# A graph attention pass on one core: the 0/1 query matrices are kept in HBM after the first layer, two products are summed in one matmul, and two scalings move to GpSimd

## The chip, the cores and the metric

The kernel runs on one core of one Trainium2 chip (trn2). The metric is the device time of one launch in microseconds, all parts of the program together. The work is done in fp32.

## What is computed

The program is a whole two-block graph network over 3125 nodes and 50000 edges, sorted by an integer key. What the change touches is the message passing of the second block, three layers of this:

```
def _message_passing(h, src, tgt, et, Wq, bq, Wk, bk, Wv, bv, Ee, Wo, bo, n_nodes):
    Q = (h @ Wq.T + bq).reshape(-1, H, DH)          # H = 4 heads, DH = 64
    K = (h @ Wk.T + bk).reshape(-1, H, DH)
    V = (h @ Wv.T + bv).reshape(-1, H, DH)
    scores = jnp.einsum('ehd,egd->ehg', Q[src], K[tgt]) / jnp.sqrt(jnp.float32(DH))
    attn = jax.nn.softmax(scores, axis=-1)
    msg = jnp.einsum('ehg,egd->ehd', attn, V[tgt]).reshape(-1, HID)
    msg = msg + Ee[et]
    proj = msg @ Wo.T + bo
    return jax.ops.segment_sum(proj, src, num_segments=n_nodes)
```

For every edge, each of the four query heads of the source attends over the four key heads of the target, and the messages are summed by source node. Softmax over four heads is unchanged when the last key is subtracted from the others, and the weights sum to one, so the kernel stores, per node, three key differences, three value differences and the last value itself: KV = 2 x 3 x 64 + 64 = 448 floats. A message is then (sum over three heads h of weight x value difference) + last value, and the last value (64 wide) is added to all four query heads later, after the sum over edges.

## The kernel before, in words

Edges are sorted by source and cut into 392 tiles of 128 edges. `attend1` (line 2150) runs once per layer. One **step** handles two tiles, so a layer has EP = 196 steps, and four tiles (two steps) make a **group**: 98 groups per layer. Each engine runs its own loop over the steps, eight unrolled steps to a turn (`ring_steps`), and the loops are held together by counting semaphores: `e.done(engine, "name", n)` waits until the mark "name" has been set for item n. Each engine works on a different step at the same time; offsets such as LOOK = 1, WEIGH = 3, ADD = 5, KEEP = 6, STORE = 7 say how many steps ahead or behind it is.

What one step n does, by engine:

- **SP** (the queue of the sync engine, which only issues DMAs): `fetch`, once per group, loads 4 columns of target indices (`pick`, line 2187) and broadcasts 512 ranks to all partitions (`spread`, line 2189, behind a wait on the mark "shown", two groups back); `window`, every step, reads two row numbers into a register and loads two 128 x 256 query windows (`qw`, lines 2195 and 2196); `store`, every step, writes the 256 x 320 sums out (line 2201).
- **GpSimd** (POOL): `ask` issues two indirect DMAs that gather the 448-float rows of the targets into `kv` (line 2223), behind a wait on "totalled"; `weigh` multiplies the third value difference by its four weights, 128 x 512 (line 2232).
- **VectorE** (DVE): `show`, once per group, compares `spread` with the partition number and makes four 128 x 128 matrices of zeros and ones, `here` (line 2315). Column e of such a matrix has a one in the row of edge e's query. `pair` multiplies every query head with every key difference (128 x 1536, line 2330), `score` sums over the 64 (line 2336), `match` makes the matrices `same` that sum edges of one source (line 2320), and once per group a softmax runs in small steps (lines 2348, 2352, 2359, 2361, 2365), its exponential on ScalarE (line 2297). The loop body is in the order show, pair, maximum, centre, score, match (odd steps), sum, reciprocal, weights.
- **TensorE** (PE): `look` picks the queries of the edges with `here` (line 2254); `total` sums over edges with `same`: the last value, 64 columns, in one product of its own (line 2265), and three products of 256 columns accumulated (line 2267). An fp32 matmul shows as two instructions in the trace.
- **ScalarE** (ACT): `weigh` scales the first two value differences, 4 query heads x 2 heads x 2 tiles = 16 instructions of 128 x 64 a step (line 2285); it copies the sums out of PSUM (line 2305).

`node_pass` between the layers gathers the sums, adds the last value (the 64 columns behind the 256) to the four heads (line 2675), transposes them (line 2531), and makes the rows of the next layer. The matrices `here` depend on the order of the edges alone and are the same in all three layers; before the change each layer makes them anew.

Of the kernel before, what the change touches and what calls it, by code (L numbers as in the profile page):

```python
# [18 lines left out]
F32 = mybir.dt.float32  # L19
BF16 = mybir.dt.bfloat16  # L20
I32 = mybir.dt.int32
ALU = mybir.AluOpType
# [4 lines left out]
P = 128  # L27
# [2121 lines left out]
def attend1(nc, g, l):  # L2149

    o = g.o1
    FETCH, WINDOW, ASK, SHOW, LOOK, WEIGH, ADD, KEEP, STORE = 6, 3, 3, 2, 1, 3, 5, 6, 7
    with Room(nc, f"at{l}") as r:
# [11 lines left out]
        wv = r.sbuf("wv", [P, 4, 2, G1, D])  # L2165
# [9 lines left out]
                 {"pick": 4, "kv": RING, "qw": 4, "spread": 2, "new": 2})  # L2175
        passed, passed_sp, set_up = r.sem("passed"), r.sem("passed_sp"), r.sem("set_up")
        with nc.Block() as block:

            @block.sync
            def _(sp):  # L2180
                def fetch(n, i, b):
# [6 lines left out]
                    e.done(sp, "shown", four(i, b, FETCH), 2, passed_sp)  # L2188
                    sp.dma_start(spread[:, c // 2 % 2, :], to_all(o.ranks[ds(first_tile * P, 4 * P)], 4 * P)).then_inc(e.dmas["spread"][c // 2 % 2], 16)
# [13 lines left out]
                def step(n, i, b):  # L2203
                    if exists(n, FETCH, EP) and (b + FETCH) % 2 == 0:
                        fetch(n, i, b)
                    if exists(n, WINDOW, EP):
                        window(n, i, b)
                    if exists(n, -STORE, EP):
                        store(n, i, b)

                ring_steps(sp, step, EP, FETCH, STORE)
                for c in range(2):
                    sp.wait_ge(e.dmas["new"][c], EP // 2 * 16)

            @block.gpsimd
            def _(pool):
                def ask(n, i, b):
# [4 lines left out]
                    for t in range(2):  # L2222
                        pool.indirect_dma_start(out=kv[:, c, t, :], out_offset=None, in_=g.kvrows[:, :],  # L2223
# [3 lines left out]
                def weigh(n, i, b):  # L2227
# [4 lines left out]
                    pool.tensor_tensor(wv[:, c % 4, :, G1 - 1, :].rearrange("p t (s d) -> p t s d", d=DG),  # L2232
# [13 lines left out]
            def _(pe):  # L2246
                def look(n, i, b):
                    c, turn = at(i, b, LOOK, RING)
                    e.done(pe, "shown", four(i, b, LOOK))
                    pe.wait_ge(e.dmas["qw"][c % 4], at(i, b, LOOK, 4)[1] * 32 + 32)  # L2250
                    e.done(pe, "paired", n + LOOK, 2)
                    for t in range(2):
                        k = c % 2 * 2 + t
                        mm = pe.matmul(pq[c % 2][:, t, :], here[:, c // 2 % 2, k * P:(k + 1) * P], qw[:, c % 4, t, :], start=True, stop=True)  # L2254
                    mm.then_inc(e["looked"], 1)

                def total(n, i, b):
# [1127 lines left out]
```

## Time and profile before

| | us |
|---|---|
| median of 3 runs | 6731.18 (6727.03 to 6736.40) |
| the profiled execution | 6730.91 |
| its span in the trace | 6729.1 |
| first, second, third attention pass, about | 2839 to 3752, 3937 to 4850, 5036 to 5950 |
| PE, DVE, ACT, POOL busy over the span | 4938.0, 4665.2, 3716.0, 3035.8 |

### The profile page before, as it was taken

Reading aid. Unit: us, or ns where it says so; the run is one execution under the profiler, and the core shown is the slowest. Engines: PE = TensorE matmul, PEld = TensorE weight load, DVE = VectorE, ACT = ScalarE, POOL = GpSimd, SP = SyncE. Lnnn points to the kernel's source line nnn. Section 1 sums busy time; section 2 is a strip of 40 time slices with the busy share of each in tenths; the row PEclk is TensorE's granted clock in tenths of the full one; section 3 lists DMA queues with packets and bytes.
Section 4 is the critical chain, followed back from the end, with each engine's and each line's share of the span. In section 5 each row is a group of like instructions: output and inputs, shape, how many; then the busy total and the mean of one; then the engine's idle time right before and its main releaser. Section 6 shows DMA issues by size and latency. Waiting matters only on the chain. (4 is left out here: it accounts for less than half of the span.)

```text
span 6729.1 us, 105786 instructions
## 1 busy us (share of the span) xinstructions
PE 4938.0 (73%) x21591; PEld 3825.1 (57%) x21591; DVE 4665.2 (69%) x7999; ACT 3716.0 (55%) x12626; POOL 3035.8 (45%) x3027
## 2 busy tenths in 40 slices
PE   0104654898970799689999779999878999977747
PEld 0003343555650688477777557777647777755536
DVE  5733388567764333499999579999759999954444
ACT  0002166233320233199999459999829999953223
POOL 0144677555533000266666446666546666640000
PEclk9998876789885899899999889999989999988779
DMA  2211211788861000288888458888648888840000
GB/s 78 66 54 44 81 39 20 221 239 243 252 200 43 29 0 0 98 246 262 263 262 263 134 178 263 261 264 262 209 115 250 261 264 262 263 128 8 3 16 19
DMA packets 758521, 1036.62 MB, mean 154 GB/s; under 512 B 160849, under 2 KB 615878, under 8 KB 758110
## 3 DMA queue, kind: packets, MB, share of 16 engines
q1 hardware_dynamic: 575938, 589.96, 29.0%
q0 software_dynamic: 129056, 389.87, 20.7%
q10 hardware_dynamic: 53312, 54.60, 2.3%
q14 instruction: 162, 1.33, 0.1%
q8 instruction: 53, 0.87, 0.1%
HBM read 720.59 MB, written 311.85 MB: 153 GB/s over the span
## 5 line engine op out<-in xcount | busy, mean ns | idle before, releaser
L2285 ACT ACTIVATE at_wv<-at_kv,at_att 128x64 f32<-128x64 f32 x9408 | 2337.2, 344 | 6.7 <-DVE at_att L2365 6.7
L2267 PE MATMUL at_pm<-at_wv,at_same 128*128 128x256 f32 x7056 | 1785.6, 389 | 0.0
L2223 POOL DMA_INDIRECT at_kv<-kvrows,at_pick x1176 | 1135.8, 966 | 910.8 <-PE at_pm L2267 635.1
L2267 PEld LDWEIGHTS at_pm<-at_wv,at_same 128*128 128x128 f32 x7056 | 1254.9, 191 | 121.5
L2330 DVE TENSOR_TENSOR at_qk<-at_pq,at_kv 128x1536 f32<-128x1536 f32 x588 | 1031.4, 1754 | 15.0 <-PE at_pq L2254 14.8
L2336 DVE TENSOR_REDUCE at_own<-at_qk 128x24 f32<-128x1536 f32 x588 | 1032.5, 1756 | 10.3
L2254 PE MATMUL at_pq<-at_qw,at_here 128*128 128x256 f32 x2352 | 624.5, 389 | 94.0 <-DMA at_qw<-places 66.9
L2265 PEld LDWEIGHTS at_pm<-at_kv,at_same 128*128 128x128 f32 x2352 | 401.1, 190 | 469.3 <-issue 199.6
L2232 POOL TENSOR_TENSOR at_wv<-at_kv,at_att 128x512 f32<-128x512 f32 x588 | 623.5, 1061 | 50.1 <-DVE at_att L2365 38.5
L2265 PE MATMUL at_pm<-at_kv,at_same 128*128 128x64 f32 x2352 | 437.7, 268 | 218.8 <-ACT at_new L2305 212.8
L2254 PEld LDWEIGHTS at_pq<-at_qw,at_here 128*128 128x128 f32 x2352 | 455.0, 195 | 171.1 <-issue 105.9
L850 POOL DMA_INDIRECT first_rec<-recs,first_o_pick x392 | 398.5, 1017 | 149.7 <-issue 121.0
L2305 ACT ACTIVATE at_new<-at_pm 128x640 f32<-128x640 f32 x588 | 405.7, 691 | 16.7 <-PE at_pm L2267 15.6
L1586 ACT ACTIVATE ga_enc<-ga_penc 128x512 f32<-128x512 f32 x196 | 117.0, 597 | 414.4 <-PE ga_penc L1517 413.1
L2499 POOL DMA_INDIRECT places<-en_qo,g_o_spot x26 | 25.3, 971 | 653.6 <-DVE en_kvo L2707 649.7
L1497 POOL DMA_INDIRECT g_u<-table,ga_ids x200 | 214.8, 1074 | 187.3 <-DMA ga_ids<-first_o_pick 101.6
L1527 PE MATMUL ga_pq<-g_ut,ga_here 128*128 128x264 f32 x784 | 249.6, 448 | 64.4 <-issue 40.8
L1497 POOL DMA_INDIRECT g_ut<-table,ga_ids x192 | 206.4, 1075 | 160.7 <-DMA ga_ids<-first_o_pick 80.9
L1553 PE MATMUL ga_pm<-ga_prod,g_u 128*128 128x272 f32 x784 | 253.3, 450 | 6.4 <-ACT ga_new L1581 4.6
L2067 ACT ACTIVATE ex_h<-ex_p,ex_b 128x256 f32<-128x256 f32 x312 | 128.7, 466 | 223.1 <-PE ex_p L2004 223.1
L1517 PE MATMUL ga_penc<-ga_ew,ga_attr 33*128 33x256 f32 x784 | 250.9, 446 | 0.4 <-DVE ga_attr L1657 0.4
L1527 PEld LDWEIGHTS ga_pq<-g_ut,ga_here 128*128 128x128 f32 x784 | 166.2, 221 | 129.0 <-issue 55.0
(645 smaller groups left out, 7960.6 us busy)
## 6 DMA issues: line engine op xcount, KB each, us to landing
o_sums<-at_new SPq DMA_DIRECT2D x588, 320.0 KB
at_qw<-places SPq DMA_DIRECT2D x1176, 128.0 KB
at_spread<-o_ranks SPq DMA_DIRECT2D x294, 256.0 KB
o_sums<-ga_new ACTq DMA_DIRECT2D x196, 272.0 KB
g_ut<-places SPq DMA_DIRECT2D x392, 132.0 KB
ga_spread<-o_ranks SPq DMA_DIRECT2D x98, 256.0 KB
at_kv<-kvrows,at_pick POOLq DMA_INDIRECT x1176
kvrows<-np_kvo SPq DMA_DIRECT2D x26, 448.0 KB, 2.6
```

The lines of the kernel that those rows point to most:

```text
L850: pool.indirect_dma_start(out=g.rec[:, t, :], out_offset=None, in_=g.recs[:, :], in_offset=bass.IndirectOffsetOnAxis(ap=g.o0.pick[:, t:t + ...
L1497: pool.indirect_dma_start(out=srow(c)[:, t, :], out_offset=None, in_=g.table0[:, :], in_offset=bass.IndirectOffsetOnAxis(ap=ids[:, s, k:k ...
L1527: mm = pe.matmul(pq[c % 2][:, t, 0:WROW], here[:, c // 2 % 2, k * P:(k + 1) * P], qw_[:, c % 4, t, :], start=True, stop=True)
L2223: pool.indirect_dma_start(out=kv[:, c, t, :], out_offset=None, in_=g.kvrows[:, :], in_offset=bass.IndirectOffsetOnAxis(ap=pick[:, c // 2, ...
L2232: pool.tensor_tensor(wv[:, c % 4, :, G1 - 1, :].rearrange("p t (s d) -> p t s d", d=DG), over(kv[:, c, :, (2 * G1 - 1) * DG:2 * G1 * DG], ...
L2254: mm = pe.matmul(pq[c % 2][:, t, :], here[:, c // 2 % 2, k * P:(k + 1) * P], qw[:, c % 4, t, :], start=True, stop=True)
L2265: pe.matmul(p[:, D:SUM1], picks, kv[:, c, t, 2 * G1 * DG:KV], start=True, stop=True)
L2267: mm = pe.matmul(p[:, 0:D], picks, wv[:, c % 4, t, h, :], start=(h == 0), stop=(h == G1 - 1))
L2285: ins = act.activation(wv[:, c % 4, t, h, s * DG:(s + 1) * DG], kv[:, c, t, (G1 + h) * DG:(G1 + h + 1) * DG], ACT.Copy, scale=att[:, c // ...
L2305: act.activation(new[:, c, :, :], pm[c][:, :, 0:SUM1], ACT.Copy).then_inc(e["kept"], 1)
L2330: dve.tensor_tensor(qk[:, b % 2, :, :, :, :], over(qs, 3, [P, 2, HG, G1, DG]), over(ks, 2, [P, 2, HG, G1, DG]), ALU.mult).then_inc(e["pair ...
L2336: dve.tensor_reduce(sc[:, b // 2 % 2, b % 2 * 8:b % 2 * 8 + 8, 0:G1], qk[:, b % 2, :, :, :, :].rearrange("p t h k d -> p (t h) k d"), AX, ...
```

## The change

1. In the first layer, `here` gets four buffers instead of two, and SP writes each group's matrices (128 x 512 fp32) to a new HBM tensor, `masks` (`keep_mask`, behind a wait on "shown" for that group). `show` waits, before it overwrites a buffer, for that store. In the second and third layer `show` is gone and `spread` isn't loaded: `fetch` loads `here` from `masks` instead, and TensorE waits for that load.
2. `kv` rows get 256 further columns. ScalarE writes the scaled first value difference there, right behind the last value, and TensorE takes both in one product of 320 columns; the second and third follow accumulated onto 256 of them. The sums now have the last value first (columns 0 to 63) and the heads behind it; `node_pass` reads them there.
3. ScalarE scales 14 instead of 16 blocks a step; the last block of the second head, for both tiles, is made by a new GpSimd multiply of 128 x 128, ahead of the one of 128 x 512.

```
-        kv = r.sbuf("kv", [P, RING, 2, KV])
+        kv = r.sbuf("kv", [P, RING, 2, KV + D])
-        spread = r.sbuf("spread", [P, 2, 4 * P])
-        here = r.sbuf("here", [P, 2, 4 * P])
+        spread = r.sbuf("spread", [P, 2, 4 * P]) if first_layer else None
+        here = r.sbuf("here", [P, 4, 4 * P])
-        wv = r.sbuf("wv", [P, 4, 2, G1, D])
+        wv = r.sbuf("wv", [P, 4, 2, G1 - 1, D])
...
             def _(sp):
-                    e.done(sp, "shown", four(i, b, FETCH), 2, passed_sp)
-                    sp.dma_start(spread[:, c // 2 % 2, :], to_all(o.ranks[ds(first_tile * P, 4 * P)], 4 * P)).then_inc(e.dmas["spread"][c // 2 % 2], 16)
+                    if first_layer:
+                        e.done(sp, "shown", four(i, b, FETCH), 2, passed_sp)
+                        sp.dma_start(spread[:, c // 2 % 2, :], to_all(o.ranks[ds(first_tile * P, 4 * P)], 4 * P)).then_inc(e.dmas["spread"][c // 2 % 2], 16)
+                    else:
+                        e.done(sp, "looked", n + FETCH + 1, 8, passed_sp)
+                        sp.dma_start(here[:, c // 2, :], g.masks[ds(four(i, b, FETCH) * P, P), :]).then_inc(e.dmas["here"][c // 2], 16)
+
+                def keep_mask(n, i, b):
+                    e.done(sp, "shown", four(i, b, 0), 0, passed_sp)
+                    sp.dma_start(g.masks[ds(four(i, b, 0) * P, P), :], here[:, b // 2 % 4, :]).then_inc(e.dmas["mask"][b // 2 % 4], 16)
...
                     if exists(n, FETCH, EP) and (b + FETCH) % 2 == 0:
                         fetch(n, i, b)
+                    if first_layer and exists(n, 0, EP) and b % 2 == 0:
+                        keep_mask(n, i, b)
...
             def _(pool):
+                    k = c % 2 * 8
+                    pool.tensor_tensor(wv[:, c % 4, :, 0, D - DG:D], kv[:, c, :, (2 * G1 - 2) * DG:(2 * G1 - 1) * DG],
+                                       over(att[:, c // 2 % 2, k:k + 8, G1 - 2].rearrange("p (t s) -> p t s", s=HG)[:, :, HG - 1], 2, [P, 2, DG]), ALU.mult)
...
             def _(pe):
-                    e.done(pe, "shown", four(i, b, LOOK))
+                    if first_layer:
+                        e.done(pe, "shown", four(i, b, LOOK))
+                    else:
+                        pe.wait_ge(e.dmas["here"][c // 2], turn * 16 + 16)
...
-                        pe.matmul(p[:, D:SUM1], picks, kv[:, c, t, 2 * G1 * DG:KV], start=True, stop=True)
-                        for h in range(G1):
-                            mm = pe.matmul(p[:, 0:D], picks, wv[:, c % 4, t, h, :], start=(h == 0), stop=(h == G1 - 1))
+                        pe.matmul(p[:, 0:SUM1], picks, kv[:, c, t, 2 * G1 * DG:KV + D], start=True, stop=False)
+                        for h in range(G1 - 1):
+                            mm = pe.matmul(p[:, DG:SUM1], picks, wv[:, c % 4, t, h, :], start=False, stop=(h == G1 - 2))
...
             def _(act):
                     for h in range(G1 - 1):
-                        for s in range(HG):
+                        for s in range(HG - h):
                             k = c % 2 * 8 + t * HG + s
-                            ins = act.activation(wv[:, c % 4, t, h, s * DG:(s + 1) * DG], kv[:, c, t, (G1 + h) * DG:(G1 + h + 1) * DG], ACT.Copy,
+                            made = wv[:, c % 4, t, 0, s * DG:(s + 1) * DG] if h else kv[:, c, t, KV + s * DG:KV + (s + 1) * DG]
+                            ins = act.activation(made, kv[:, c, t, (G1 + h) * DG:(G1 + h + 1) * DG], ACT.Copy,
                                                  scale=att[:, c // 2 % 2, k, h:h + 1])
...
             def _(dve):
-                    e.done(dve, "looked", n + SHOW + 1, 4)
-                    dve.tensor_scalar(here[:, s, :], spread[:, s, :], g.lane[:, :], None, ALU.is_equal).then_inc(e["shown"], 1)
+                    e.done(dve, "looked", n + SHOW + 1, RING)
+                    if not early(n, SHOW, RING):
+                        dve.wait_ge(e.dmas["mask"][c // 2], turn * 16)
+                    dve.tensor_scalar(here[:, c // 2, :], spread[:, c // 2 % 2, :], g.lane[:, :], None, ALU.is_equal).then_inc(e["shown"], 1)
...
-                    if exists(n, SHOW, EP) and (b + SHOW) % 2 == 0:
+                    if first_layer and exists(n, SHOW, EP) and (b + SHOW) % 2 == 0:
                         show(n, i, b)
```

## Rows read from the trace of the kernel before

**Rows 1.** Busy time by engine in stretches of the first and third pass.
```profile
core 0: us, PE busy (x) PEld busy (x) DVE busy (x) ACT busy (x) POOL busy (x), PEclk, DMA share, GB/s
...
3200.00:3400.00 200.00, 184.14 (x889) 151.18 (x889) 194.73 (x245) 199.98 (x778) 132.75 (x134) 1.00 0.87 262
5200.00:5400.00 200.00, 184.19 (x891) 151.47 (x890) 194.78 (x246) 199.95 (x780) 133.13 (x135) 1.00 0.88 261
```

**Rows 2.** The maximum on VectorE, one per group, from 3000 to 3600 us.
```profile
L2348 DVE TENSOR_REDUCE at_mx<-at_own x67: 214/216/218, 3004.1 to 3598.4; 128x16 f32<-128x64 f32 x67
```

**Rows 3.** Timeline of VectorE in one group: start, us, engine, line, operation.
```profile
3308.56 1.75 DVE L2330 TENSOR_TENSOR at_qk<-at_pq,at_kv 128x1536 f32<-128x1536 f32 x1
...
3316.46 0.68 DVE L2320 TENSOR_TENSOR at_same<-at_own,g_o_rank 128x512 f32<-128x512 f32 x1
...
3317.06 0.48 DVE L2315 TENSOR_SCALAR at_here<-at_spread,g_lane 128x512 f32<-128x512 f32 x1
...
3317.45 1.75 DVE L2330 TENSOR_TENSOR at_qk<-at_pq,at_kv 128x1536 f32<-128x1536 f32 x1
```

**Rows 4.** Timeline of ScalarE in the same group.
```profile
3308.90 2.02 ACT L2285 ACTIVATE at_wv<-at_kv,at_att 128x64 f32<-128x64 f32 x8
...
3313.45 3.92 ACT L2285 ACTIVATE at_wv<-at_kv,at_att 128x64 f32<-128x64 f32 x16
...
3317.28 0.69 ACT L2305 ACTIVATE at_new<-at_pm 128x640 f32<-128x640 f32 x1
...
3317.86 2.01 ACT L2285 ACTIVATE at_wv<-at_kv,at_att 128x64 f32<-128x64 f32 x8
```

**Rows 5.** Timeline of the SP queue in that group.
```profile
3307.57 0.51 SPq L2187 DMA_DIRECT2D at_pick<-g_o_pick  x1
...
3308.90 0.34 SPq L2189 DMA_DIRECT2D at_spread<-o_ranks  x1
...
3310.26 1.63 SPq L2196 DMA_DIRECT2D at_qw<-places  x2
...
3312.18 0.41 SPq L2201 DMA_DIRECT2D o_sums<-at_new  x1
...
3316.72 0.52 SPq L2187 DMA_DIRECT2D at_pick<-g_o_pick  x1
```

**Rows 6.** Waits of the SP queue between 3200 and 3600 us: total, times, longest.
```profile
SPq L357 <- DVE at_here L2315: 27.9, 44, 1.0
```

**Rows 7.** Timeline of GpSimd over one step without a wait on TensorE.
```profile
3321.64 1.06 POOL L2232 TENSOR_TENSOR at_wv<-at_kv,at_att 128x512 f32<-128x512 f32 x1
...
3322.86 0.98 POOL L2223 DMA_INDIRECT at_kv<-kvrows,at_pick  x1 [0.16 <-issue]
...
3325.11 1.06 POOL L2232 TENSOR_TENSOR at_wv<-at_kv,at_att 128x512 f32<-128x512 f32 x1
```

**Rows 8.** Groups of GpSimd instructions, whole span: the one of 128 elements.
```profile
L725 POOL TENSOR_SCALAR_AFFINE_SELECT g_ident<-g_ident 128x128 f32<-128x128 f32 x1 | 0.3, 282 | 0.2 <-POOL g_upper L723 0.2
```

**Rows 9.** Timeline of TensorE over one tile.
```profile
3300.08 0.41 PE L2265 MATMUL at_pm<-at_kv,at_same 128*128 128x64 f32 x2 [0.27 <-ACT at_new L2305]
...
3300.32 1.51 PE L2267 MATMUL at_pm<-at_wv,at_same 128*128 128x256 f32 x6
...
3301.68 0.33 PE L2265 MATMUL at_pm<-at_kv,at_same 128*128 128x64 f32 x2
```

**Rows 10.** Timeline of GpSimd and VectorE early in the first pass.
```profile
2866.09 1.06 POOL L2232 TENSOR_TENSOR at_wv<-at_kv,at_att 128x512 f32<-128x512 f32 x1
...
2866.39 1.06 DVE L2315 TENSOR_SCALAR at_here<-at_spread,g_lane 128x512 f32<-128x512 f32 x1
```

**Rows 11.** DMA issues of the whole span: KB each.
```profile
at_spread<-o_ranks SPq DMA_DIRECT2D x294, 256.0 KB
```

**Rows 12.** Busiest DMA stretches elsewhere: a gather stage and the final store.
```profile
1260.00:1270.00 10.00, 10.00 (x43) 6.88 (x42) 8.65 (x22) 4.22 (x8) 7.63 (x7) 1.00 0.98 301
...
6718.00:6724.00 6.00, 0.00 (x0) 0.00 (x0) 0.00 (x0) 0.00 (x0) 0.00 (x0) 0.50 1.03 343
```

More of the change, by code:

```diff
@@ L2174, in attend1 @@
                          "weighted_a", "weighted_p", "totalled", "kept"],
-                 {"pick": 4, "kv": RING, "qw": 4, "spread": 2, "new": 2})
+                 {"pick": 4, "kv": RING, "qw": 4, "spread": 2, "here": 4, "mask": 4, "new": 2})
         passed, passed_sp, set_up = r.sem("passed"), r.sem("passed_sp"), r.sem("set_up")
@@ L2213, in _ @@
                     sp.wait_ge(e.dmas["new"][c], EP // 2 * 16)
+                if first_layer:
+                    for c in range(4):
+                        sp.wait_ge(e.dmas["mask"][c], (EP // 2 + 3 - c) // 4 * 16)
             @block.gpsimd
@@ L2222, in ask @@
                     for t in range(2):
-                        pool.indirect_dma_start(out=kv[:, c, t, :], out_offset=None, in_=g.kvrows[:, :],
+                        pool.indirect_dma_start(out=kv[:, c, t, 0:KV], out_offset=None, in_=g.kvrows[:, :],
                                                 in_offset=bass.IndirectOffsetOnAxis(ap=pick[:, c // 2, c % 2 * 2 + t:c % 2 * 2 + t + 1], axis=0)
@@ L2248, in look @@
                     c, turn = at(i, b, LOOK, RING)
-                    e.done(pe, "shown", four(i, b, LOOK))
+                    if first_layer:
+                        e.done(pe, "shown", four(i, b, LOOK))
+                    else:
+                        pe.wait_ge(e.dmas["here"][c // 2], turn * 16 + 16)
                     pe.wait_ge(e.dmas["qw"][c % 4], at(i, b, LOOK, 4)[1] * 32 + 32)
@@ L2253, in look @@
                         k = c % 2 * 2 + t
-                        mm = pe.matmul(pq[c % 2][:, t, :], here[:, c // 2 % 2, k * P:(k + 1) * P], qw[:, c % 4, t, :], start=True, stop=True)
+                        mm = pe.matmul(pq[c % 2][:, t, :], here[:, c // 2, k * P:(k + 1) * P], qw[:, c % 4, t, :], start=True, stop=True)
                     mm.then_inc(e["looked"], 1)
@@ L2311, in show @@
                 def show(n, i, b):
-                    s = (b + SHOW) // 2 % 2
-                    dve.wait_ge(e.dmas["spread"][s], at(i, b, SHOW, 4)[1] * 16 + 16)
-                    e.done(dve, "looked", n + SHOW + 1, 4)
-                    dve.tensor_scalar(here[:, s, :], spread[:, s, :], g.lane[:, :], None, ALU.is_equal).then_inc(e["shown"], 1)
+                    c, turn = at(i, b, SHOW, RING)
+                    dve.wait_ge(e.dmas["spread"][c // 2 % 2], at(i, b, SHOW, 4)[1] * 16 + 16)
+                    e.done(dve, "looked", n + SHOW + 1, RING)
+                    if not early(n, SHOW, RING):
+                        dve.wait_ge(e.dmas["mask"][c // 2], turn * 16)
+                    dve.tensor_scalar(here[:, c // 2, :], spread[:, c // 2 % 2, :], g.lane[:, :], None, ALU.is_equal).then_inc(e["shown"], 1)
                 def match(n, i, b):
@@ L2529, in turn @@
                         for k in range(KD):
-                            src = tb[:, n % TB, 0, t, k * P:(k + 1) * P] if update else g.u[:, 2 * n + t, k * P:(k + 1) * P]
+                            src = tb[:, n % TB, 0, t, DG + k * P:DG + (k + 1) * P] if update else g.u[:, 2 * n + t, k * P:(k + 1) * P]
                             mm = pe.transpose(pt[:, k, t * P:(t + 1) * P], src, g.ident[:, :])
@@ L2673, in add @@
                     link("a", dve.tensor_tensor(tb[:, n % TB, 0, :, :], tb[:, n % TB, 0, :, :], tb[:, n % TB, 1, :, :], ALU.add))
-                    v = tb[:, n % TB, 0, :, 0:D].rearrange("p t (s d) -> p t s d", d=DG)
-                    dve.tensor_tensor(v, v, over(tb[:, n % TB, 0, :, D:SUM1], 2, [P, 2, HG, DG]), ALU.add).then_inc(m["added"], 1)
+                    v = tb[:, n % TB, 0, :, DG:SUM1].rearrange("p t (s d) -> p t s d", d=DG)
+                    dve.tensor_tensor(v, v, over(tb[:, n % TB, 0, :, 0:DG], 2, [P, 2, HG, DG]), ALU.add).then_inc(m["added"], 1)
                 def centre(n):
@@ L3274, in gps_kernel @@
         g.o1 = Order(room, scratch, "o1", SUM1)
+        g.masks = scratch("masks", (EP // 2 * P, 4 * P), F32)
         g.hc = scratch("hc", (NPAD, QKV), F32)
```

3 lines of the change are left out of this document (2 added, 1 removed).

## The prediction, made before the change was run

> **What bounds the kernel now.** I read the busy time of each engine in stretches first, because the change touches the three attention passes and little else. Inside a pass ScalarE has no idle time (199.98 of 200 us), VectorE is at 97%, TensorE at 92%, GpSimd at 66%, the DMA engines at 0.87 to 0.88 with 262 GB/s, and the first and third pass look alike [rows 1]. So ScalarE and VectorE are both near their limit, and a gain on one alone stops at the other.
>
> The pace comes from the start times of one instruction per group of four tiles: 66 distances in 3598.4 - 3004.1 = 594.3 us, 9.005 us a group [rows 2]. A pass has 98 groups, so 0.1 us a group is 9.8 us a pass.
>
> The timelines give each engine's own floor. VectorE: one group, from start to start, takes 3317.45 - 3308.56 = 8.89 us where nothing holds it up [rows 3]. ScalarE: 3317.86 - 3308.90 = 8.96 us, in which sixteen scalings take 3317.28 - 3313.45 = 3.83 us, 0.239 each [rows 4]. ScalarE sets the pace by a hair, and VectorE is 0.1 us behind it.
>
> The SP queue is not counted as busy, so I read it. Its group goes from 3307.57 to 3316.72, and is full from end to end: two window loads take 1.63 us after a distance of 1.02 in which row numbers are read; a store comes 0.29 us after them and takes 0.41 [rows 5]. The waits view says how much of that is waiting: 27.9 us over 44 groups for VectorE's `here`, 0.63 us each [rows 6]. SP alone would need 9.00 - 0.63 = 8.37 us a group. That is the third engine close to the bound.
>
> **The change part by part.** *ScalarE* loses 2 scalings a step, 4 a group: 4 x 0.239 = 0.96, so 8.96 becomes 8.00 us. It is no longer the bound in any pass.
>
> *VectorE*, passes two and three, loses `show`. It starts at 3317.06 and the next instruction at 3317.45: 0.39 us a group from 8.89, which leaves 8.50 [rows 3]. In the first pass it keeps all, 8.89. Its new wait there is for a store issued four groups earlier; behind it stand all of VectorE's instructions, but the buffer ring of four gives that store some 25 us, so I price it at nothing.
>
> *TensorE*: the columns are the same (64 + 3 x 256 before, 320 + 2 x 256 after), one pair of instructions a tile is gone. A tile takes 3301.68 - 3300.08 = 1.60 us, its first pair 0.24 of it and the six others 1.36, 0.226 each [rows 9]. A pair of 320 columns should take 2 x 0.226 x 1.25 = 0.57, so a tile 0.57 + 0.90 = 1.47. That is 0.1 less on an engine that had room: worth nothing by itself, but it keeps TensorE (184 of 200 us, 4.14 a step) below the new pace of 4.25 a step.
>
> *GpSimd* gains a multiply of 128 x 128 a step. The trace has none of this size. Lower end: a one-input operation on 128 elements, 0.28 us [rows 8]; upper end: the existing multiply of four times the size, 1.06 us [rows 7]. I take 0.35, near the lower, since a quarter of 1.06 is 0.27 and some fixed part must be added. A step without a wait on TensorE takes 3325.11 - 3321.64 = 3.47 us [rows 7], so 3.82 after, hidden under 4.25. At the upper end it is 4.53, over today's 4.50 (9.005 / 2): cover gone.
>
> *SP and DMA, passes two and three*: `fetch` issues one load of 256 KB in place of a broadcast of 256 KB [rows 11]; its wait is now for TensorE's `look`, which `window` behind it waits for anyway. I price the exchange at nothing: SP stays at 8.37, just under VectorE's 8.50. The traffic is unchanged: 262 GB/s x 4.50 us = 1180 KB a step, which at 4.25 us is 278 GB/s.
>
> *SP and DMA, first pass*: a new store a group. The nearest row is the existing store: 0.29 us from the issue ahead of it and 0.41 of its own, 0.70 in all [rows 5]; the least it can cost is the 0.41 alone. It is on the queue's path, and behind it stand the window loads for which TensorE's `look` waits. SP then needs 8.37 + 0.70 = 9.07 us a group (8.78 at the lower price): more than VectorE's 8.89, and more than today's 9.005. The data itself is 256 KB a group, 131 KB a step, so 1311 KB in 4.54 us, 289 GB/s. The engines moved 301 GB/s in a gather stage and 343 in the final store [rows 12], so I let it pass.
>
> *Node passes and starts of passes* keep their instructions; only column offsets change. Nothing.
>
> **The sum**, against the profiled execution of 6730.91 (span 6729.1; the median of the runs is 6731.18, 0.3 above it, which I ignore):
> - passes two and three: 2 x 98 x (9.005 - 8.50) = 99 us less; I take 97, as a row of least delay is seldom met by all;
> - first pass: 98 x (9.07 - 9.005) = 6 us more.
>
> 6731 - 97 + 6 = **6640 us**. The late engine after the change is VectorE in the later passes and SP in the first.
>
> **The rivals.**
>
> *SP has room in the first pass* (the store costs 0.41, or SP runs ahead far enough). Then VectorE sets it at 8.89, 98 x 0.115 = 11 us less, rounded for the same friction to 10: 6731 - 97 - 10 = 6624. For it: the wait of rows 6 is an average, and loads are issued three and six steps ahead.
>
> *VectorE and GpSimd get in each other's way in the first pass.* A `show` that started at 2866.39 beside a GpSimd multiply of 2866.09 to 2867.15 took 1.06 us [rows 10], where the one beside no multiply took 0.48 [rows 3]: 0.58 more, and it ended only after the multiply. Today the two are out of step; a longer GpSimd step may bring them together, every group. VectorE would need 8.89 + 0.58 = 9.47: 98 x 0.465 = 46 us more, 6731 - 97 + 46 = 6680. The Trainium skill (SBUF — State Buffer, "SBUF: two separate sides") states the same as a rule that speaks against giving GpSimd more work: the two share a pair of ports under an exclusive lock, and the loser waits for the whole instruction. By that rule the trace agrees where they met. It doesn't say how often they meet.
>
> *SP is a little slower than its waits say.* At 8.60 a group it sets all passes: first 9.30, 29 us more, the later ones 8.60, 79 less: 6681.
>
> *SP is the bound already* (the slower side). If its wait of 0.63 is not to be had back, for the register reads or the chain from VectorE to SP to TensorE fill it, SP needs 9.00 now and 9.70 in the first pass: 68 us more there and nothing gained later, 6799. The place is the queue of SP between two `pick` loads. It decides from where 98 x (F + 0.70 - 9.005) + 196 x (F - 9.005) is zero, a floor F of 8.77. For it: the queue is full in rows 5. Against it: rows 6, a wait in every group. Between F of 8.73 and 8.81 nothing measurable changes.
>
> *DMA has no more to give than 262 GB/s.* Then the first pass goes to 1311 / 262 = 5.00 us a step, 196 x 0.50 = 98 us more, and the later ones stay: 6829. Against it are the rates of rows 12 and that ScalarE, not DMA, has no idle time in rows 1.
>
> *The small multiply costs 1.06.* GpSimd sets all passes at 4.53: 588 x 0.03 = 16 us more, 6747.
>
> *The change doesn't do what it says*: not here, the diff drops `show` from the later passes in so many words.
>
> **How the numbers follow.** Forecast 6640: 0.40. SP has room, 6624: 0.22. Shared ports, 6680: 0.10. SP at 8.60, 6681: 0.12. No measurable change: 0.05. SP bound already, 6799: 0.06. DMA, 6829: 0.03. GpSimd, 6747: 0.02. What a measurement can tell from no change is about 0.2%, 13 us, so faster is 0.40 + 0.22 + 0.10 + 0.12 = 0.84, within it 0.05, slower 0.11. The range runs from below the second case (SP's lower price, VectorE at its least distances and a few us from earlier starts: 6612) to past the two cases at 6680, 6700; it leaves out the last four cases, 0.16. Nearly all chance lies on the faster side, so one range stands.
>
> **What the profile of the changed kernel should show.** 8.5 us between the maxima on VectorE in passes two and three, with ScalarE no longer at 100%; 9.05 to 9.1 in the first, with SP's wait for `here` gone and its `pick` loads evenly apart. 1.47 us for a tile on TensorE, 0.3 to 0.4 us for the small multiply. In the first pass `show` stays at 0.48: if it is near 1.06, the ports decide. I am wrong if GpSimd or the DMA waits show up ahead of VectorE, or if the later passes stay above 8.8.

## The result, and the profile after

The changed kernel takes **6683.62 us** (median of 5 runs, 6681.57 to 6705.81) against 6731.18 before: ratio **0.9936**, 95% interval 0.9919 to 0.9952. That is 48 us less, where 91 were forecast: inside the range, with the sign right, and about half the size (0.64% against 1.35%). The profiled execution took 6690.21 us (span 6688.4).

Distances between the maxima on VectorE, as in [rows 2], give the group's time in the first and in the third pass (the second is like the third). Columns: duration minimum/median/maximum in ns, first and last start in us.

```profile
L2371 DVE TENSOR_REDUCE at_mx<-at_own x63: 206/207/215, 3004.7 to 3590.6; 128x16 f32<-128x64 f32 x63
...
L2371 DVE TENSOR_REDUCE at_mx<-at_own x47: 211/214/217, 5300.6 to 5697.5; 128x16 f32<-128x64 f32 x47
```

The first pass goes at 585.9 / 62 = 9.45 us a group, the third at 396.9 / 46 = 8.63, where the forecast had 9.07 and 8.50. In lengths, from the first to the last instruction on the pass's buffers: 949.4, 873.6 and 874.3 us, where each pass of before took 913.4 to 913.6. So the first pass lost 36 us, the others won 40 and 39, and what lies outside the passes took 3993 us against 3990. Nearly the whole difference to the forecast is therefore in two terms: 30 us too little charged to the first pass, 18 too much expected of the others.

Busy time by stretch, as in [rows 1] (us of each engine with its instructions, TensorE's granted clock, DMA share, GB/s):

```profile
3200.00:3400.00 200.00, 167.94 (x670) 123.30 (x669) 193.53 (x232) 170.30 (x650) 142.19 (x169) 0.99 0.91 275
4300.00:4500.00 200.00, 180.65 (x742) 137.03 (x742) 193.76 (x231) 189.15 (x720) 155.18 (x185) 1.00 0.91 274
```

ScalarE is idle for 30 us of 200 in the first pass and for 11 in the second: it is off the path, as forecast. VectorE looks just as busy in both, 97%, though the first is 9% slower. The next rows show what fills it. They are VectorE's group for `show` between 3200 and 3400 us, and the timelines of GpSimd and VectorE around one of them:

```profile
L2338 DVE TENSOR_SCALAR at_here<-at_spread,g_lane 128x512 f32<-128x512 f32 x21 | 18.3, 874 | 0.0
```

```profile
3311.57 0.41 POOL L2247 TENSOR_TENSOR at_wv<-at_kv,at_att 128x128 f32<-128x128 f32 x1
3311.93 1.05 POOL L2249 TENSOR_TENSOR at_wv<-at_kv,at_att 128x512 f32<-128x512 f32 x1
...
3312.03 1.25 DVE L2338 TENSOR_SCALAR at_here<-at_spread,g_lane 128x512 f32<-128x512 f32 x1
```

`show` takes 874 ns on the mean where it took 478, and the one shown ends 0.30 us after GpSimd's multiply ends (3313.28 against 3312.98). This is what [rows 10] showed once, now in most groups. It looks like the rival of the shared ports; the experiments have to say whether it is the cause.

The SP queue in one group of the first pass, as in [rows 5]:

```profile
3304.65 0.52 SPq L2188 DMA_DIRECT2D at_pick<-g_o_pick  x1
3305.53 0.34 SPq L2191 DMA_DIRECT2D at_spread<-o_ranks  x1
3306.22 0.36 SPq L2198 DMA_DIRECT2D masks<-at_here  x1
3307.72 1.53 SPq L2205 DMA_DIRECT2D at_qw<-places  x2
3309.64 0.41 SPq L2210 DMA_DIRECT2D o_sums<-at_new  x1
3311.66 1.52 SPq L2205 DMA_DIRECT2D at_qw<-places  x2
```

And what the engines wait for in the first pass, between 3200 and 3600 us (total us, times, longest):

```profile
POOL at_kv L2237 <- PE at_pm L2287: 67.4, 39, 4.2
ACT at_new L2326 <- DMA o_sums<-at_new: 56.0, 37, 2.6
...
PE at_pq L2274 <- DMA at_qw<-places: 19.8, 18, 1.9
```

The waits of the SP queue, which [rows 6] show for the kernel before, have no row at all in this stretch: SP doesn't wait. Two of the three rows above name transfers that SP issues: ScalarE waits for the store of the sums, TensorE for the window loads. That speaks for SP as the bound.

The other terms of the forecast: a tile on TensorE and the small multiply on GpSimd.

```profile
5300.59 0.70 PE L2285 MATMUL at_pm<-at_kv,at_same 128*128 128x320 f32 x2
5301.12 1.03 PE L2287 MATMUL at_pm<-at_wv,at_same 128*128 128x256 f32 x4
5301.99 1.03 PE L2274 MATMUL at_pq<-at_qw,at_here 128*128 128x256 f32 x4
```

```profile
L2247 POOL TENSOR_TENSOR at_wv<-at_kv,at_att 128x128 f32<-128x128 f32 x47 | 19.3, 411 | 1.0
```

A tile takes 5301.99 - 5300.59 = 1.40 us (1.47 forecast). The small multiply lasts 0.41 us, and the next starts 0.36 after it (0.35 forecast).

### The profile page after: what moved, and what is told of

The parts are those of the page before. It is cut to its first block and busy times, and to the rows that moved or that the text cites. A ratio compares the mean times of both kernels' runs of the same rounds, so it can differ in the third digit from the quotient of the medians.

```text
span 6688.4 us, 100232 instructions
## 1 busy us (share of the span) xinstructions
PE 4806.4 (72%) x19239; PEld 3556.0 (53%) x19239; DVE 4622.7 (69%) x7803; ACT 3465.6 (52%) x11450; POOL 3254.7 (49%) x3615
## 5 line engine op out<-in xcount | busy, mean ns | idle before, releaser
L2306 ACT ACTIVATE at_kv<-at_kv,at_att 128x64 f32<-128x64 f32 x4704 | 1237.9, 336 | 9.8 <-DVE at_att L2388 7.8
L2287 PE MATMUL at_pm<-at_wv,at_same 128*128 128x256 f32 x4704 | 1212.4, 380 | 0.0
L2285 PE MATMUL at_pm<-at_kv,at_same 128*128 128x320 f32 x2352 | 877.4, 455 | 250.0 <-ACT at_new L2326 225.9
L2353 DVE TENSOR_TENSOR at_qk<-at_pq,at_kv 128x1536 f32<-128x1536 f32 x588 | 1030.1, 1752 | 28.0 <-PE at_pq L2274 26.2
L2287 PEld LDWEIGHTS at_pm<-at_wv,at_same 128*128 128x128 f32 x4704 | 898.2, 191 | 250.2 <-issue 3.5
L2306 ACT ACTIVATE at_wv<-at_kv,at_att 128x64 f32<-128x64 f32 x3528 | 955.5, 335 | 0.0
L2247 POOL TENSOR_TENSOR at_wv<-at_kv,at_att 128x128 f32<-128x128 f32 x588 | 241.8, 411 | 41.6 <-DVE at_att L2388 30.0
```

The source lines that it names most:

```text
L2285: pe.matmul(p[:, 0:SUM1], picks, kv[:, c, t, 2 * G1 * DG:KV + D], start=True, stop=False)
L2287: mm = pe.matmul(p[:, DG:SUM1], picks, wv[:, c % 4, t, h, :], start=False, stop=(h == G1 - 2))
L2306: ins = act.activation(made, kv[:, c, t, (G1 + h) * DG:(G1 + h + 1) * DG], ACT.Copy, scale=att[:, c // 2 % 2, k, h:h + 1])
L2353: dve.tensor_tensor(qk[:, b % 2, :, :, :, :], over(qs, 3, [P, 2, HG, G1, DG]), over(ks, 2, [P, 2, HG, G1, DG]), ALU.mult).then_inc(e["pair ...
```

## The experiments

Each is timed against the kernel before on the same chip. "Group" is the distance of VectorE's maxima in the first / second / third pass; before it is 9.005 / 9.005 / 9.002, after the change 9.45 / 8.63 / 8.63. None of them leaves out any of the computation. They are told in the order of the argument; the texts of the first two were written after the results of the four that follow them. In the texts on record, theory A says that SP's queue is full and sets the first pass (in the earliest texts all three passes), theory B that the ports shared by VectorE and GpSimd set the first pass and VectorE the others.

**The change taken apart.** First its second and third parts alone (one product for values and first head's products, two scalings on GpSimd), with every pass treated as the first and the mask store left out:

```diff
-    first_layer = l == 0
+    first_layer = True
...
-                def keep_mask(n, i, b):
...
-                    if first_layer and exists(n, 0, EP) and b % 2 == 0:
-                        keep_mask(n, i, b)
```

> Parts 2 and 3 alone (one product less, two scalings on GpSimd); the 0/1 matrices are made anew in every pass as before, and nothing is stored. Theory A (SP): SP needs 8.4 to 8.6 us a group, VectorE 8.89, so all passes run at 8.9: 294 x 0.1 = 30 us less than before's 6731, 6700. Theory B (collisions of `show` with the longer GpSimd step): they happen in all three passes, 9.3 to 9.45 us a group, 6820 to 6860.

Measured: 6703.07 us, ratio 0.9962 (0.9950 to 0.9975), group 8.915 / 8.913 / 8.912, `show` at 482 ns. Then the masks alone, with all sixteen scalings a step on ScalarE, no small multiply on GpSimd and the values' product apart:

```diff
-                        for s in range(HG - h):
+                        for s in range(HG):
...
-                        pe.matmul(p[:, 0:SUM1], picks, kv[:, c, t, 2 * G1 * DG:KV + D], start=True, stop=False)
-                        for h in range(G1 - 1):
+                        pe.matmul(p[:, 0:DG], picks, kv[:, c, t, 2 * G1 * DG:KV], start=True, stop=True)
+                        for h in range(G1):
```

> Part 1 alone: the matrices are kept in HBM, but ScalarE scales all sixteen blocks, GpSimd has its one multiply, and the last value has a product of its own (the sums keep the new layout, which costs nothing). Theory A: the first pass is set by SP at 9.3 to 9.45 us a group, 30 to 45 us more than before; the later ones by ScalarE at 8.96, 9 us less; 6750 to 6770. Theory B: GpSimd's step is as short as before and stays out of step with `show`; the first pass is at 9.0, 6720 to 6731.

Measured: 6757.26 us, ratio 1.0039 (1.0025 to 1.0053), group 9.316 / 8.960 / 8.955. The busy row of its third pass (columns as above):

```profile
5200.00:5400.00 200.00, 185.22 (x896) 152.45 (x896) 188.75 (x225) 200.00 (x785) 134.23 (x135) 1.00 0.90 263
```

Neither part is worth much alone: 0.09 us a group the first, 0.045 in the later passes the second. In the second run the row has ScalarE at 200.00 of 200, so ScalarE's own pace is 8.96, as worked out from [rows 4], and 9.005 was something else's. By the first run VectorE with all its work can go at 8.91. That run relieves ScalarE, but it also has another difference that wasn't intended: from the reciprocal to the weights VectorE takes 0.30 us in every group, where the kernel before takes 0.46 in two of four (more on this below). So its 0.09 isn't the worth of ScalarE's relief alone. The first pass is slow with the masks alone too, so its loss comes with the mask store, with or without the small multiply: 9.316 against 9.005.

**Is the first pass bound by SP?** The mask store and the mask load go to ScalarE's queue; nothing else moves.

```diff
-                    sp.dma_start(g.masks[ds(four(i, b, 0) * P, P), :], here[:, b // 2 % 4, :]).then_inc(e.dmas["mask"][b // 2 % 4], 16)
+                    act.dma_start(g.masks[ds(four(i, b, 0) * P, P), :], here[:, b // 2 % 4, :]).then_inc(e.dmas["mask"][b // 2 % 4], 16)
...
-                        sp.dma_start(here[:, c // 2, :], g.masks[ds(four(i, b, FETCH) * P, P), :]).then_inc(e.dmas["here"][c // 2], 16)
+                    act.dma_start(here[:, c // 2, :], g.masks[ds(four(i, b, FETCH) * P, P), :]).then_inc(e.dmas["here"][c // 2], 16)
```

> The stores and loads of the 0/1 matrices are issued by ScalarE's queue instead of SP's; all else as in the changed kernel. Theory A (SP's queue is full and sets all three passes: about 8.6 us a group of its own work, 0.7 more in the first pass): SP falls below VectorE, so the later passes go from 8.63 to 8.50 us a group and the first from 9.45 to about 8.9 to 9.0; 196 x 0.13 + 98 x 0.5 = about 75 us less than the changed kernel's 6684, 6610. Theory B (in the first pass `show` on VectorE collides with GpSimd's longer step, mean 0.92 us instead of 0.48; the later passes are at VectorE's own pace): nothing changes, 9.45 and 8.63, 6684. Both at once: the later passes gain, the first only a little, 6650 to 6665.

Measured: 6649.74 us, ratio 0.9880 (0.9863 to 0.9896), group 8.938 / 8.635 / 8.633. Its busy row and its `show` in the first pass, and the SP queue's wait there:

```profile
3200.00:3400.00 200.00, 176.17 (x717) 131.51 (x716) 196.55 (x246) 183.72 (x691) 151.52 (x179) 1.00 0.94 293
```

```profile
L2344 DVE TENSOR_SCALAR at_here<-at_spread,g_lane 128x512 f32<-128x512 f32 x23 | 11.9, 517 | 0.0
```

```profile
SPq L357 <- DVE at_here L2344: 13.8, 27, 1.1
```

The first pass wins back 0.51 us a group, SP waits for VectorE again, and `show` falls back to about 0.5 us though nobody touched the ports. The DMA engines move 293 GB/s: the case that they could give no more than 262 is out. The later passes don't move, although 0.7 us of SP's work a group is gone: SP doesn't set them. The Trainium skill (Trainium Kernel Development and Optimization, "Key Constraints") says that issuing transfers from several queues saves only the sequencer's issue time; the trace agrees in so far as time on SP is what was won here, and it was worth 0.5% of the kernel.

**Is it the ports?** `show` is written as an operation on two tensors, of which the second, the lane numbers, stands in PSUM; once with SP's queue as it is, once with the mask transfers on ScalarE's queue.

```diff
-                    dve.tensor_scalar(here[:, c // 2, :], spread[:, c // 2 % 2, :], g.lane[:, :], None, ALU.is_equal).then_inc(e["shown"], 1)
+                    dve.tensor_tensor(here[:, c // 2, :], spread[:, c // 2 % 2, :], own[:, 384:385].to_broadcast([P, 4 * P]), ALU.is_equal).then_inc(e["shown"], 1)
```

> `show` of the first pass compares with a column held in PSUM as a two-input operation, so that it leaves the ports shared with GpSimd alone; it should cost 0.60 us from start to start like `match`, 0.21 more than an undisturbed `show`. SP's queue is untouched. Theory B (collisions set the first pass): 8.89 + 0.21 = 9.10 us a group instead of 9.45, 34 us less, 6650. Theory A (SP sets it): the first pass stays at 9.3 to 9.45, 6670 to 6684. The later passes stay at 8.63 by both.

Measured: 6680.09 us, ratio 0.9932 (0.9915 to 0.9948), group 9.375 / 8.610 / 8.608. All of its `show` in the first pass:

```profile
L2338 DVE TENSOR_TENSOR at_here<-at_spread,at_own x64: 677/677/679, 3004.9 to 3595.4; 128x512 f32<-128x512 f32 x64
```

> Both edits together. If A and B each hold back a part, only this one reaches VectorE's pace in the first pass: 9.10 us a group, and 8.50 in the later ones, 6684 - 34 - 25 = 6625. If A alone is right it is slower than the queue edit alone by 98 x 0.2 = 20 us; if B alone is right it equals the PSUM edit alone, 6650.

Measured: 6660.21 us, ratio 0.9897 (0.9881 to 0.9914), group 9.115 / 8.611 / 8.606.

GpSimd never holds this form up: it takes 677 to 679 ns, 64 times, beside a scatter of 475 to 1891 in the changed kernel. The Trainium skill (SBUF — State Buffer, "Who interferes with whom") says that an instruction of VectorE with one input in SBUF, outside the two-port modes, doesn't contend with GpSimd; by that rule the trace agrees. Yet with all collisions gone the first pass goes only from 9.45 to 9.375. With SP relieved, the dearer form costs what it costs, 8.94 + 0.20 = 9.14 (9.115 measured): there VectorE is the bound. So the collisions account for 0.075 us a group at most, and one more rival is out, that moving SP's work helps only because it ends the collisions: here they are gone and 9.375 stays. SP has no wait in this run either, and its four register reads are 0.08 us a group shorter than in the changed kernel (1.49 against 1.57), as much as the whole gain. That VectorE's longer `show` costs anything by itself isn't shown.

**More work for SP.** One register read more a group, its value unused:

```diff
                         fetch(n, i, b)
+                        if exists(n, 0, EP):
+                            sp.value_load(o.base[0:1, ds(n * 2, 1)], min_val=0, max_val=NPAD - 1)
```

> One more read of a row number per group on SP's queue, its value unused, in all passes; nothing else. Such a read with its register work should take 0.4 to 0.6 us (0.27 for the read itself). Theory A: every group grows by all of it, 294 x 0.4 to 0.6 = 120 to 175 us more than the changed kernel, 6800 to 6860. Theory B and VectorE's own pace in the later passes: SP has room for it, at most 30 us more.

Measured: 6824.29 us, ratio 1.0143 (1.0126 to 1.0160), group 10.034 / 9.168 / 9.146. The first pass pays 0.58 for the read: SP's queue is full there. The later ones pay 0.53, so SP has little room in them either, and this run alone can't say how much.

**Less work for SP.** The same reads without the assert on their bounds, in the changed kernel:

```diff
-                        v = sp.value_load(o.base[0:1, ds(n * 2 + (2 * WINDOW + t), 1)], min_val=0, max_val=NPAD - 1)
+                        v = nc.s_assert_within(sp.value_load(o.base[0:1, ds(n * 2 + (2 * WINDOW + t), 1)]), 0, NPAD - 1,
+                                               skip_runtime_bounds_check_because="bases are row numbers below NPAD")
```

> The changed kernel with one thing cheaper on SP: the four reads of a row number a group leave out the assert of its bounds (about 20 ns each, and what part of the register arithmetic of 150 ns belongs to it is not known). Theory A (SP sets the first pass, VectorE the later ones): the first pass falls by what SP saves, between 0.08 (the asserts alone) and 0.4 us a group, from 9.45 to 9.05 to 9.37, and the later passes stay at 8.63. Theory B (port collisions set the first pass): 9.45 stays, as do the later passes.

Measured: 6640.57 us, ratio 0.9876 (0.9860 to 0.9891), group 8.933 / 8.635 / 8.635, with `show` at 499 ns. SP waits for VectorE again, 0.70 us a group, between 3200 and 3600 us:

```profile
SPq L357 <- DVE at_here L2339: 30.3, 43, 1.2
```

No transfer changed its queue or its place, and no work was taken off VectorE or GpSimd; still the first pass is as fast as with the masks on ScalarE's queue. Then the same in the kernel before:

> The kernel before, with only the assert left out of SP's four reads of a row number a group; on the changed kernel this took about a microsecond of work a group off SP. The prediction's step that SP had room in the kernel before: no change, 9.00 a group in all passes, ratio within 0.999 to 1.001, and SP's wait for VectorE's query matrices grows from 0.6 to about 1.6 us a group. The rival of the prediction in which SP was the bound already: 8.96 or less, a gain of 13 us or more.

Measured: 6728.00 us, ratio 1.0002 (0.9993 to 1.0011), group 8.998 / 9.000 / 9.002. Its SP waits between 3200 and 3600 us, which answer to [rows 6]:

```profile
SPq L357 <- DVE at_here L2316: 76.2, 44, 2.0
```

76.2 / 44 = 1.73 us a group against 0.63: leaving out the assert on four reads takes 1.10 us off SP's work, and all of it became waiting. In the kernel before SP wasn't the bound.

What SP does in a group of the first pass, added up from its instructions in the trace (us a group, mean over 82 and 78 groups of the two kernels, number in brackets, each line rounded by itself):

```
                                   before         changed
DMA issues                         3.03 (8)       3.39 (9)
register reads                     1.20 (4)       1.57 (4)
register arithmetic, waits, rest   1.85 (39)      1.98 (43)
gaps between them, under 0.12      2.18           2.39
gaps over 0.12 (mostly waiting)    0.71           0.13
sum                                8.98           9.45
```

The mask store is 0.36 + 0.13 + 0.21 = 0.70 us, to the digit what the forecast gave it. The rest is the reads: the same four take 0.37 us more, 0.39 each instead of 0.30. (The waits view lists none of the changed kernel's last 0.13 as a wait.) With the masks alone the same count has the reads at 0.26 us a group more than before, 0.37 each, and 9.07 + 0.26 = 9.33 is close to the 9.316 measured there.

**What sets the later passes?** In the changed kernel's third pass, VectorE from the reciprocal to the weights in two groups:

```profile
5302.90 0.27 DVE L2384 RECIPROCAL at_own<-at_own 128x16 f32<-128x16 f32 x1
5303.36 0.20 DVE L2388 TENSOR_TENSOR at_att<-at_exl,at_own 128x48 f32<-128x48 f32 x1 [0.19 <-DVE at_own L2384]
...
5311.58 0.27 DVE L2384 RECIPROCAL at_own<-at_own 128x16 f32<-128x16 f32 x1
5311.88 0.20 DVE L2388 TENSOR_TENSOR at_att<-at_exl,at_own 128x48 f32<-128x48 f32 x1
```

0.46 us in one group and 0.30 in another, with the same two instructions. Between them stand waits on ScalarE's and GpSimd's scalings of five steps ago. In the slow groups the trace has an arithmetic instruction of 40 ns on VectorE's own sequencer (the part of the engine that reads its instructions and waits) there, for the number waited for, and a wait of 21 ns behind it, both after the wait on the reciprocal; in the fast ones there is a single wait. Both kinds come back in every turn of the loop of four groups.

The kernel before has them too. Its maxima in four groups in a row, of which the first two have the slow kind:

```profile
3211.08 0.21 DVE L2348 TENSOR_REDUCE at_mx<-at_own 128x16 f32<-128x64 f32 x1
...
3220.24 0.22 DVE L2348 TENSOR_REDUCE at_mx<-at_own 128x16 f32<-128x64 f32 x1
...
3229.31 0.22 DVE L2348 TENSOR_REDUCE at_mx<-at_own 128x16 f32<-128x64 f32 x1
...
3238.20 0.22 DVE L2348 TENSOR_REDUCE at_mx<-at_own 128x16 f32<-128x64 f32 x1
```

The distances are 9.16, 9.07 and 8.89 us, and the fourth of the turn is 8.89 again. Between 3200 and 3600 us and between 5200 and 5600 every turn repeats them within 0.01, and their mean is 9.00, the pace of the kernel. The idle time sits before the centring and the weights (5200 to 5400 us, busy time in us and mean in ns, then the idle time before them):

```profile
L2352 DVE TENSOR_TENSOR at_cen<-at_own,at_mx 128x64 f32<-128x64 f32 x23 | 5.2, 225 | 1.2
...
L2365 DVE TENSOR_TENSOR at_att<-at_exl,at_own 128x48 f32<-128x48 f32 x22 | 4.5, 204 | 2.5 <-ACT at_wv L2285 2.1
```

The profile puts it down to ScalarE's scalings. If that wait were real, it would stay when it is moved. So three waits are put where VectorE has a long instruction running:

```diff
+                        e.done(dve, "exped", c, 2)
                         e.done(dve, "scored", n - 1)
                         dve.tensor_reduce(mx[:, s, :], sc[:, s, :, :], AX, ALU.max).then_inc(e["topped"], 1)
                     if group:
                         e.done(dve, "topped", c)
-                        e.done(dve, "exped", c, 2)
...
                     if group:
+                        e.done(dve, "weighted_a", n - 5)
+                        e.done(dve, "weighted_p", n - 5)
                         e.done(dve, "exped", c)
...
                         e.done(dve, "inverted", c)
-                        e.done(dve, "weighted_a", n - 5)
-                        e.done(dve, "weighted_p", n - 5)
```

In the kernel before:

> The kernel before, with only the place of three waits on VectorE changed: the waits for ScalarE's and GpSimd's scalings of five steps ago stand ahead of the sum of the exponentials instead of behind the reciprocal, and the wait for the exponentials of two groups ago ahead of the maximum. No instruction on data is added or taken away. Theory R (register arithmetic for a wait's threshold costs VectorE time where it stands between two dependent small instructions, and VectorE set the pace before): the distance from the reciprocal to the weights is 0.30 us in all four groups of a loop turn instead of 0.30 to 0.46, the group goes from 9.005 to 8.96 (ScalarE's own pace, seen in the run with the masks alone), 294 groups x 0.045 = 13 us less, ratio 0.998. Rival Q (ScalarE set the pace before and VectorE's small gaps cost nothing): no change within 0.1%, 9.00.

Measured: 6719.15 us, ratio 0.9987 (0.9978 to 0.9996), group 8.971 / 8.949 / 8.961. ScalarE is busy for 200.00 of 200 us in the third pass (columns as above): its pace, as expected.

```profile
5200.00:5400.00 200.00, 184.86 (x894) 151.78 (x893) 196.91 (x246) 200.00 (x783) 133.32 (x135) 1.00 0.89 264
```

The distance from the reciprocal to the weights is 0.30 us in every group, the idle time before the weights falls from 2.5 to 0.8 us, and none comes up where the waits now stand: VectorE wasn't waiting for ScalarE. In the changed kernel:

> The changed kernel with the same three waits moved. Theory R with SP just under VectorE: the later passes go from 8.63 to 8.57 or a little above, where SP's own work of 8.57 us a group stops them, and SP's waits stay absent; the first pass stays at 9.45, since SP sets it. 196 x 0.05 = 10 us less than the changed kernel, ratio to before about 0.992. Rival Q (the register arithmetic is hidden): 8.63 stays, ratio 0.9936. Rival S (SP is far below 8.57): the later passes reach 8.50.

Measured: 6657.21 us, ratio 0.9895 (0.9879 to 0.9910), group 9.417 / 8.494 / 8.494. The rows of the centring and the weights between 5200 and 5400 us, first of the changed kernel:

```profile
L2375 DVE TENSOR_TENSOR at_cen<-at_own,at_mx 128x64 f32<-128x64 f32 x23 | 5.2, 224 | 1.9 <-DVE at_mx L2371 1.4
...
L2388 DVE TENSOR_TENSOR at_att<-at_exl,at_own 128x48 f32<-128x48 f32 x23 | 4.7, 204 | 2.5 <-DVE at_own L2384 2.1
```

The same two rows with early waits:

```profile
L2375 DVE TENSOR_TENSOR at_cen<-at_own,at_mx 128x64 f32<-128x64 f32 x24 | 5.4, 225 | 0.8
...
L2388 DVE TENSOR_TENSOR at_att<-at_exl,at_own 128x48 f32<-128x48 f32 x24 | 4.9, 204 | 0.8
```

Idle time of 1.9 + 2.5 = 4.4 us over 23 groups becomes 1.6 over 24: 0.19 less 0.07, 0.12 us a group, against 0.14 measured. All four distances of a turn in the third pass are now 8.49, where the changed kernel has 8.49, 8.49, 8.87 and 8.67. The later passes are at the 8.50 of the forecast. It also shows that SP's work there is at most 8.49, below the 8.57 that I had worked out from the run with one more read and given as theory R's stop: that estimate was wrong, rival S of the text was right.

**Both cures.** Masks on ScalarE's queue and early waits:

> The changed kernel with the mask transfers issued on ScalarE's queue, and the three waits of VectorE moved. SP now has 0.7 us of room a group in every pass, so only VectorE is left: later passes 8.50 to 8.53 (theory R), first pass 8.94 less 0.05 = 8.89. Against the run with ScalarE's queue alone (6650, 0.988) that is 294 x 0.1 = 29 us less at best: about 6625, ratio 0.985. Rival Q (register arithmetic hidden): 8.63 and 8.94 stay, 0.988.

Measured: 6622.89 us, ratio 0.9843 (0.9829 to 0.9856), group 8.988 / 8.495 / 8.494. In its profile the first pass has one wait of 3.4 us for a gather; from 3200 to 3400 us the group is 8.92, where 8.89 was expected. Everything on SP as in the change, with reads without the assert and early waits:

> The changed kernel, mask transfers still on SP, with both cures on it: the three waits of VectorE moved, and SP's reads of row numbers without the assert. If SP's work sets the first pass and VectorE's the later ones, the two gains add: first pass 8.91 to 8.94 (as with plain reads alone), later passes 8.49 (as with early waits alone). That is 98 x 0.51 = 50 and 196 x 0.14 = 27 us off the changed kernel's profiled 6690: about 6613, ratio to before 0.983. If a shared cause lies behind both (the port, or the memory), the sum is less than that: over 6630.

Measured: **6611.18 us**, ratio **0.9826** (0.9813 to 0.9840), group 8.909 / 8.490 / 8.488. The first-pass row of maxima:

```profile
L2373 DVE TENSOR_REDUCE at_mx<-at_own x67: 205/213/217, 3004.8 to 3592.8; 128x16 f32<-128x64 f32 x67
```

The gains add, so the two causes are separate. This version beats both kernels: 118 us under the 6728.95 that the kernel before took beside it, against the 48 of the change as it was.

## Why the prediction was half right

*What bounds the kernel before*: ScalarE 8.96 was right (early waits in the kernel before, and the masks alone). "ScalarE sets the pace by a hair, and VectorE is 0.1 us behind it" was wrong. VectorE set it, at 9.00, and ScalarE was 0.04 ahead of that, at 8.96. SP's 8.37 was right for the kernel before: it had 0.63 to spare, and giving it 1.10 more changed nothing.

*"VectorE: one group, from start to start, takes 3317.45 - 3308.56 = 8.89 us where nothing holds it up"*: **this is the step that failed for the later passes.** 8.89 is the distance in two of the four groups that a turn of the loop holds, those in which no threshold (the number that a semaphore has to reach) is worked out behind the reciprocal; the other two take 9.07 and 9.16. Over all groups the idle time before the weights and the centring is 0.1 us more (2.5 and 1.2 us over 22 groups before, 0.8 each with early waits). I took the floor from one group and the pace from 66 distances, and read their difference as slack. VectorE's 9.00 less the 0.39 of `show` is 8.61, against 8.63 measured. The subtraction of `show` itself, 0.39, was right: 8.89 - 0.39 = 8.50, and 8.494 was reached once the arithmetic was moved. The term missed by 0.13 x 196 = 25 us; a pass now ends 22.9 us after the start of its last product of queries and keys instead of 26.2, which gave 7 back over the two. That the change of SP's work in the later passes is worth nothing came true, for SP doesn't set them, but its reads grew there too (0.37 and 0.34 us each), and SP was close behind VectorE instead of at 8.37.

*"SP then needs 8.37 + 0.70 = 9.07 us a group"*: **the step that failed for the first pass.** That SP would be the bound there, for this reason, was right, and so was 0.70 for the store. Left out was that SP's other instructions don't keep their price: its register reads went from 0.30 to 0.39 us each, 0.37 a group. 9.07 + 0.37 = 9.44, against 9.45. The forecast took SP's floor as the group less its waits, which holds only while every instruction on the queue costs what it cost before.

*TensorE, GpSimd, DMA*: 1.40 for a tile (1.47), 0.36 for the small multiply (0.35), 293 GB/s reached: right, and none decides. ScalarE off the path: right.

*The rivals.* "SP is a little slower than its waits say" had the total, 6681, by a wrong way: its 9.30 for the first pass was near, but its later passes at 8.60 were to be SP's, and they are VectorE's. "VectorE and GpSimd get in each other's way" named a sign that did come true, `show` near 1.06 in the first pass, and the forecast read it as proof: "the ports decide". They don't. With the collisions gone 9.375 remains; with SP relieved `show` falls back to 0.50. The slower side (SP bound already) is excluded by the kernel before with plain reads, whose time didn't change where this rival wanted a gain. "SP has room in the first pass" is out too: SP was the bound there.

*Open*: why SP's register reads get longer; the last section has what the trace says of it.

## What to carry to other kernels

A floor read from one group of an unrolled loop is the floor of that group: take it from as many as the loop has, or from the idle column of the grouped rows, before calling the difference to the mean pace slack. A queue that isn't counted as busy has a budget all the same. Add up its instructions, and if one more lifts it over the next engine, look at what else is on it: here an assert on four reads cost 1.10 us a group, more than the new store. And a longer instruction beside a late engine may be a symptom: relieve the suspected bound and see whether it heals by itself.

## What the runs showed of the hardware

- Waiting for a number that has to be worked out isn't free. It cost 0.15 to 0.16 us between two dependent small instructions on VectorE (0.46 against 0.30), and nothing where a long instruction covers it. Moving three waits won 0.14 us a group, 26 us over the later passes of the changed kernel.
- A register read on SP takes 0.26 us at least, and 0.27 at the median in the kernel before. Its mean in the first pass was 0.30 before, 0.39 after the change, and 0.36 with the masks on ScalarE's queue; single ones go up to 1.1 us. It isn't SP's own load that stretches them, for with reads without the assert, where SP waits 0.7 us a group, they still take 0.39. The change taken apart says more: with the small multiply and no masks they take 0.32, with the masks and no small multiply 0.37. So most of it goes with the masks, though not with which queue issues them. By what means isn't shown. Reads that start beside GpSimd's small multiply are longer in the first pass of the changed kernel (0.47 against 0.38), but shorter in that of the run with the masks on ScalarE's queue (0.29 against 0.37), so this is no explanation.
- The assert on a read's bounds shows as 20 ns of its own, but 0.27 us a read went with it: register arithmetic of about 0.15 us and the gaps between.
- `show` beside GpSimd's multiply takes up to 1.89 us in the changed kernel instead of 0.48; as an operation with its second input in PSUM it took 0.68 all 64 times. With early waits in the kernel before, a few of its `show` met GpSimd too (mean 0.54), and the group still was at ScalarE's pace.
